# Mamba layer with experts beside it: expert outputs scattered to token order during the scan rows instead of gathered back at the end

## The chip, the cores and the metric

The kernel runs on one core of one Trainium2 chip, in one launch. The metric is the device time of that launch in microseconds, a median over runs; lower is better. The engines are named as in the profile: PE (TensorE), DVE (VectorE), ACT (ScalarE), POOL (GpSimd, whose queue also issues the indirect DMAs here) and SP (SyncE, which issues most plain DMAs). The kernel is written by hand with one instruction stream for each engine and semaphores between them, so nothing is reordered by a scheduler.

## The reference, cut to what matters

Two layers over `x` of 8 × 512 tokens of width 128, each of the form `x = x + s * silu(g)`, where `s` and `g` are made from the same layer norm of `x`:

```python
    s = _L0_attn_ref(xn, ...)          # recurrent fast-weight attention, 32 chunk steps
    g = _silu(_L0_ffn_ref(xn, ...))    # 8 gated experts, top 2
    x = x + s * g
    xn = _layernorm(x, axis=-1)
    s = _L1_attn_ref(xn, ...)          # selective state-space scan, d_inner 256, 16 states
    g = _silu(_L1_ffn_ref(xn, ...))    # 8 experts, top 2, capacity 640 rows each
    x = x + s * g
```

The experts of layer 1 take at most `C = 640` token rows each, in token order; the rest are dropped. A token has at most two outputs, each times its gate weight, added up:

```python
        xin = x_pad[idx]                                          # [E, C, d]
        h = jax.nn.relu(jnp.einsum('ecd,edh->ech', xin, w1) + b1[:, None, :])
        out = jnp.einsum('ech,ehd->ecd', h, w2) + b2[:, None, :]
        out = out * jnp.where(valid, tok_w, 0.0)[:, :, None]
        final = jnp.zeros((S + 1, d), xf.dtype).at[idx.reshape(-1)].add(out.reshape(-1, d))[:S]
```

## The kernel before, in words

**Layer 0** runs to about 800 us. Its 32 chunk steps hold the recurrence on DVE, and its own expert tiles run beside them; those outputs already go to a token-ordered DRAM array `y_tok` by indirect scatters on POOL (L727), after rows of `slots_x` that carry place and gate weight (`meta`), and are loaded plainly by SP afterwards (L589).

**Layer 1, the scan.** The 4096 tokens are 8 batch rows `c` of 512 (`row(c, s)` on every engine). In a row there are 16 state indices `n`, each for two halves `g` of the 256 channels. ACT makes the decays (`decays`, L1426), DVE multiplies the input into PSUM (`inject`, L1929) and runs the scan along 512 tokens (`scan`, L1938). The state is then multiplied by the row of C: the product. PE sums the products of the 16 indices by matmuls with an identity into PSUM bank 4 (half 0, `sum_g0`, L1039) and bank 5 (half 1, `sum_g1`, L1044). `finish` (L1905) multiplies the sums by the gate on DVE, and `out_proj` (L1065) projects them; ACT copies the result with `s1_copy` (L1465).

Who makes the products depends on the row. `own(c)` is true for rows 0 and 7: there DVE makes both (`own_products`, L1947 and L1949). In rows 1 to 6 POOL does (L766 for half 0, L777 for half 1). For half 1 POOL also adds seven pairs of products first (L781), so that PE needs 9 sums (`UNITS`) instead of 16. The states have two buffers, the products of half 0 four, those of half 1 three, so `scan` waits for the product of two indices earlier, and a product waits for the PE sums that free its buffer (`y0_used`, `y1_used`).

**Layer 1, the experts.** `dispatch(1)` on DVE makes a slot for each token and choice. POOL scatters the token rows to `slots_x1` by 64 indirect DMAs (L755), beside row 0 of the scan; after 48 of them it makes the deltas of row 1 (`delta_sum` L739, `delta_h` L743). Each expert is cut into 14 `piece`s (`PIECES`): 2 of transposes (L998), 8 of the first product (L1001), 2 of the second (L1006), 2 of transposes back (L1010); PE does a piece into bank 7, and ACT takes it out (L1359, L1362, L1366, L1373) before the next can start. `piece_units(c, n)` says which of the 112 pieces go to which index: 10 in row 1, 20 or 21 in rows 2 to 6 (so four or five indices of a row have two), none in row 7. PE does the first piece of an index ahead of its half-1 sums and the second at the end; ACT does both at the end of the same index, behind the decays. At the end of an expert ACT stores the 640 output rows to `slots_y1` (L1377) and loads the next-but-one expert.

**The end.** In row 7 POOL has no products. It waits for the eighth store and gathers the two expert rows of every token with 64 indirect DMAs (L801) into `K` (`y1_first`) and `xnT`, each 128 tokens. After the last `finish` ACT scales them by the gate weights (L1489), DVE adds the two (L1979), ACT takes the silu (L1500), DVE multiplies by `s` and adds to `x` (L1984, L1985), and SP stores (L660), in eight groups of four tiles in the order `LAST_ORDER`.

Of the kernel before, what the change touches and what calls it, by code (L numbers as in the profile page):

```python
# [13 lines left out]
P = 128  # L14
# [6 lines left out]
E = 8  # L21
# [86 lines left out]
def build(nc, d):  # L108
# [5 lines left out]
    with ExitStack() as ctx:  # L114
# [15 lines left out]
        slots_x1 = dram("slots_x1", [E * CAP, D])  # L130
        slots_y1 = dram("slots_y1", [E * CAP, D])
# [49 lines left out]
        sl_get = sb("sl_get", [P, 2, NT], I32)  # L181
# [243 lines left out]
        y1_gathered = [sem(f"y1_gathered{g}") for g in range(G4)]  # L425
        y1_scaled = sem("y1_scaled")
# [22 lines left out]
        LAST_ORDER = (0, 1, 4, 5, 6, 2, 3, 7)  # L449

        def own(c):

            return c in (0, LAST)

        def product(c, g, n):


            if n < 0:
                c, n = c - 1, n + NS
            if own(c):  # L460
                return (own_g0, own_g1)[g], (NS if c else 0) + n + 1
            return (yc_ready, yc_g1_ready)[g], (c - 1) * NS + n + 1

        UNITS = NS // 2 + 1

        def units(c):
            return NS if own(c) else UNITS

        def units_before(c):
            return NS + (c - 1) * UNITS if c else 0  # L470

        def unit_ready(c, u):


            if own(c):
                return product(c, 1, u)
            if u < UNITS - 2:
                return y_paired, (c - 1) * (UNITS - 2) + u + 1
            return product(c, 1, u + NS - UNITS)

        def piece_units(c, n):

            if own(c):
                return ()
            if c == 1:
                return (n - ROW1_START,) if n >= ROW1_START else ()
            twice = (2, 6, 9, 10, 11) if c <= 3 else (2, 6, 9, 11)
            q = NS - ROW1_START + (c - 2) * 20 + min(c - 2, 2) + n + sum(m < n for m in twice)
            return (q, q + 1) if n in twice else (q,)

        def expert_parts(e):

            k = e % 2
            return ((w_e1[k], d["w_e1"][e * P:(e + 1) * P, :]), (flat(w_e2[k]), d["w_e2"][:, e * FC * D:(e + 1) * FC * D]),
                    (xg1[k], slots_x1[e * CAP:(e + 1) * CAP, :].rearrange("(i p) c -> p i c", p=P)))
# [21 lines left out]
        def _(sp):  # L517
# [36 lines left out]

            sp.wait_ge(scattered, 16 * 2 * NT)
# [102 lines left out]
            for k, g in enumerate(LAST_ORDER):  # L658
                sp.wait_ge(out_ready, k + 1)
# [5 lines left out]
        def _(pool):  # L665
# [24 lines left out]
            for r in range(E * CAP // (4 * P)):  # L690
                pool.dma_start(slots_x1[r * 4 * P:(r + 1) * 4 * P, :].rearrange("(p i) c -> p i c", p=P),
                               pad[:, :, 0:D]).then_inc(zeroed, 16)
# [51 lines left out]

            pool.wait_ge(slots_ready, 2)
            pool.wait_ge(xn_ready, 2 * NT)
            for i in range(NT):
                if i == 3 * NT // 4:
                    for g in range(GD):
                        delta_sum(1, 1, g)  # L750
                    for g in range(GD):
                        delta_h(1, 1, g)
                for j in range(2):

                    pool.indirect_dma_start(out=slots_x1, out_offset=bass.IndirectOffsetOnAxis(ap=sl_put[:, j, i:i + 1], axis=0),  # L755
                                            in_=xn[:, i, :], in_offset=None, bounds_check=E * CAP - 1,
                                            oob_is_err=False).then_inc(scattered1, 16)

            def row(c, s):
                for n in range(NS):  # L760
# [7 lines left out]
                    u = n // 2 if n < NS - 2 else n - NS + UNITS  # L768
                    whole = n % 2 or n >= NS - 2
# [4 lines left out]
                    else:  # L774

                        since(pool, y_paired, (c - 1) * (UNITS - 2) + u)
                    pool.tensor_tensor(y, st_g1[:, n % 2, :], cn, ALU.mult).then_inc(yc_g1_ready, 1)  # L777
                    if n % 2 and n < NS - 2:
# [3 lines left out]
                    if n in (10, 11):  # L782
                        delta_sum(c + 1, 1 - s, n - 10)
                    if n in (12, 13):
                        delta_h(c + 1, 1 - s, n - 12)

            for c in range(1, LAST):
# [3 lines left out]
            pool.wait_ge(y1_stored, 16 * (E + 1))  # L791
            pool.wait_ge(inp_ps, B * 2 * GD)
            pool.wait_ge(scanned, LAST * GD * NS)
            pool.wait_ge(y0_used, LAST * NS)
            pool.wait_ge(y1_used, units_before(LAST))
            for g in LAST_ORDER:
                if g == 2:
                    pool.wait_ge(s1_ps, LAST)
                for i in range(4 * g, 4 * g + 4):
                    for j, dst in enumerate((y1_first, xnT[:].rearrange("p (i c) -> p i c", c=D))):  # L800
                        pool.indirect_dma_start(out=dst[:, i, :], out_offset=None, in_=slots_y1,  # L801
                                                in_offset=bass.IndirectOffsetOnAxis(ap=sl_get[:, j, i:i + 1], axis=0)
                                                ).then_inc(y1_gathered[g], 16)
# [3 lines left out]
        def _(pe):  # L807
# [244 lines left out]
            def last_sums(c, n):  # L1052

                if own(c):
                    sum_g1(c, NS - 2 + n)
                else:
                    for u in ((UNITS - 3, UNITS - 2), (UNITS - 1,))[n]:
                        sum_g1(c, u)
# [9 lines left out]
            def row(c, s):  # L1068
# [3 lines left out]
                pairs = {n: (n // 2 - 2,) for n in range(4, NS, 2)}  # L1072
                for n in range(NS):
# [7 lines left out]
                    if now:  # L1081
                        piece(now[0])
                    for u in (each if own(c) else pairs).get(n, ()):
                        sum_g1(c, u)
# [25 lines left out]
                    if len(now) == 2:  # L1110
                        piece(now[1])
# [25 lines left out]
        def _(act):  # L1137
# [4 lines left out]
            act.sem_inc(y1_stored, 16)  # L1142
# [124 lines left out]

            step(0, False, start=True)
# [83 lines left out]
            def piece(q):  # L1352
# [15 lines left out]
                else:  # L1368
                    w = min(4, CT - 4 * (p - 12))
                    if p == 12:  # L1370

                        act.wait_ge(y1_stored, 16 * (e + 1))
                    i = act.activation(yg1[:, 4 * (p - 12):4 * (p - 12) + w, :], bank[:, 0:w * D].rearrange("p (i c) -> p i c", c=D), ACT.Copy)  # L1373
                i.then_inc(moe_out, 1)
                if p == PIECES - 1:
                    act.wait_ge(moe_out, q + 1)
                    act.dma_start(slots_y1[e * CAP:(e + 1) * CAP, :].rearrange("(i p) c -> p i c", p=P), yg1).then_inc(y1_stored, 16)  # L1377
                    if e + 2 < E:
                        for dst, src in expert_parts(e + 2):
# [48 lines left out]
            def row(c, s):  # L1428
                t = 1 - s
                r, r2 = c + 1, c + 2  # L1430
                for n in range(NS):
# [4 lines left out]
                    if n == 4 and c:  # L1436
                        s1_copy(c - 1)
# [16 lines left out]
                    for q in piece_units(c, n):  # L1454
# [29 lines left out]
            def scale(g):  # L1484

                act.wait_ge(y1_gathered[g], 16 * 8)
                for j, dst in enumerate((y1_first, xnT[:].rearrange("p (i c) -> p i c", c=D))):
                    for i in range(4 * g, 4 * g + 4):
                        a = act.activation(dst[:, i, :], dst[:, i, :], ACT.Copy, scale=w12[:, j, i:i + 1])  # L1489
                a.then_inc(y1_scaled, 1)  # L1490

            for g in LAST_ORDER[:2]:
                scale(g)
# [544 lines left out]
```

## Time and profile before

| | us |
|---|---|
| median of three runs | 1470.47 (1465.73 to 1471.45) |
| time of the profiled execution | 1481.23 |
| its span | 1479.4 |
| busy in the span: PE, DVE | 984.2 (67%), 1269.7 (86%) |
| busy in the span: ACT, POOL | 706.4 (48%), 690.7 (47%) |
| row 0 of the layer 1 scan (first scan at 856.96) | 92.33, DVE busy 75.53 |
| rows 1 to 6 (949.29 to 1330.94) | 381.65 |
| row 7 (to the end of its last scan, 1445.97) | 115.03 |
| from there to the end | 33.43 |

A row of the scan is counted from its first scan to the first scan of the next. The timeline view gives start, duration, engine, line, operation, tiles, and in square brackets how long the engine had been idle and what ended that. Tile names are those of the memory: `K` and `xnT` are also the two halves of the gathered outputs, `LR` and `Q` the states of the two halves, `cv` the rows of B, `xn` and `O` the rows of C, `V` and `wd_a` decays, `ps` the PSUM banks.

### The profile page before, as it was taken

To read this page: it belongs to the slowest core of one execution; us is meant where nothing else is said; L and a number is where in the kernel's file an instruction comes from. 1 tells how busy PE (TensorE), PEld (TensorE's weight loads), DVE (VectorE), ACT (ScalarE), POOL (GpSimd) and SP (SyncE) were. 2 spreads that over 40 slices of the span, in tenths; PEclk is the share of its full clock that TensorE was granted. 3 is DMA by queue.
4 is the path that set the end of the run, shared out by engine and by line. 5 is a ranking of instruction groups with operands and counts; after the bars stand their busy time and mean duration, and the time that the engine had idled before them with its cause. 6 is when DMAs were issued, how large, how long until landed. Compare 5 with 4: busy or idle time off the path is not lost. (4 is left out here: it accounts for less than half of the span.)

```text
span 1479.4 us, 15825 instructions
## 1 busy us (share of the span) xinstructions
PE 984.2 (67%) x3548; PEld 571.7 (39%) x3549; DVE 1269.7 (86%) x2437; ACT 706.4 (48%) x1337; POOL 690.7 (47%) x628
## 2 busy tenths in 40 slices
PE   4670135877787777777436773798898788984442
PEld 2130123555555555555335421344444343432110
DVE  6768999999999999999999795999797878987465
ACT  3542212455554455555323452585766757682125
POOL 5003772223223222222110074898888778797720
PEclk9865556899999999999756785899999998997666
DMA  9992111000000000000423042364544445335421
GB/s 371 230 183 50 36 45 26 18 20 21 21 21 18 20 20 19 20 20 10 145 85 86 38 172 74 118 218 146 177 151 138 162 144 175 131 140 151 108 32 57
DMA packets 94434, 141.22 MB, mean 95 GB/s; under 512 B 22067, under 2 KB 66880, under 8 KB 89904
## 3 DMA queue, kind: packets, MB, share of 16 engines
q1 hardware_dynamic: 72784, 110.27, 24.8%
q0 software_dynamic: 10688, 22.67, 5.5%
q10 hardware_dynamic: 10912, 7.73, 1.8%
q8 instruction: 16, 0.26, 0.1%
q14 instruction: 34, 0.28, 0.1%
HBM read 108.02 MB, written 34.74 MB: 96 GB/s over the span
## 5 line engine op out<-in xcount | busy, mean ns | idle before, releaser
L1039 PE MATMUL ps<-Q,ident 128*128 128x512 f32 x256 | 151.6, 687 | 41.1 <-issue 23.9
L1929 DVE TENSOR_TENSOR ps<-ps,cv 128x512 f32<-128x512 f32 x256 | 163.0, 683 | 17.9 <-ACT ps L1461 17.9
L727 POOL DMA_INDIRECT y_tok<-xnT,meta x72 | 77.1, 1070 | 143.6 <-ACT xnT L1209 136.8
L704 POOL DMA_INDIRECT slots_x<-xn,sl_put x64 | 76.1, 1189 | 127.4 <-DVE sl_put L1585 108.2
L766 POOL TENSOR_TENSOR Q<-LR,xn 128x512 f32<-128x512 f32 x80 | 101.9, 1274 | 43.6 <-PE ps L1039 17.7
L878 PE MATMUL ps<-wd_a,xn 128*128 x576 | 95.4, 316 | 36.7 <-ACT xn L1203 36.7
L888 PE MATMUL ps<-x,ident 128*128 128x64 f32 x512 | 74.0, 298 | 61.3 <-issue 49.4
L511 POOL TENSOR_TENSOR x<-x 128x512 f32<-128x512 f32 x27 | 31.8, 1178 | 175.9 <-DVE x L1731 175.9
L755 POOL DMA_INDIRECT slots_x<-xn,sl_put x64 | 64.6, 1009 | 103.7 <-DVE sl_put L1598 84.6
L888 PEld LDWEIGHTS ps<-x,ident 128*128 128x128 f32 x512 | 73.4, 218 | 75.6 <-issue 72.1
L861 PE MATMUL ps<-wg_a,xnT 128*128 x144 | 93.5, 736 | 12.8 <-issue 11.1
L878 PEld LDWEIGHTS ps<-wd_a,xn 128*128 128x128 f32 x576 | 80.3, 216 | 50.2 <-issue 48.7
L1221 ACT ACTIVATE x<-x 128x128 f32<-128x128 f32 (+1 forms) x127 | 32.0, 277 | 135.5 <-DVE x L1755 54.5
L1039 PEld LDWEIGHTS ps<-Q,ident 128*128 128x128 f32 x256 | 50.6, 213 | 116.0 <-issue 80.1
L1938 DVE TENSOR_TENSOR_SCAN LR<-V,ps 128x512 f32<-128x512 f32 x64 | 77.6, 1212 | 20.6 <-ACT V L1426 20.6
L1044 PE MATMUL ps<-Q,ident 128*128 128x512 f32 x116 | 70.4, 697 | 28.8 <-issue 17.9
L868 PE MATMUL ps<-ident,xn 128*128 128x128 f32 x288 | 46.8, 287 | 58.3 <-DVE xn L1676 58.3
L896 PE MATMUL ps<-x,ident 128*128 128x128 f32 x256 | 43.4, 325 | 63.1 <-POOL x L511 31.5
L1938 DVE TENSOR_TENSOR_SCAN LR<-wd_a,ps 128x512 f32<-128x512 f32 x64 | 77.6, 1212 | 6.9 <-ACT wd_a L1426 4.3
L862 PE MATMUL ps<-wu_a,xnT 128*128 x144 | 80.9, 646 | 0.0
L1938 DVE TENSOR_TENSOR_SCAN Q<-wd_a,ps 128x512 f32<-128x512 f32 x64 | 76.5, 1195 | 0.0
L1938 DVE TENSOR_TENSOR_SCAN Q<-V,ps 128x512 f32<-128x512 f32 x64 | 76.5, 1195 | 0.0
(343 smaller groups left out, 2775.2 us busy)
## 6 DMA issues: line engine op xcount, KB each, us to landing
cv<-bc_scr SPq DMA_DIRECT2D x64, 512.0 KB
xn<-bc_scr SPq DMA_DIRECT2D x24, 1024.0 KB
O<-bc_scr SPq DMA_DIRECT2D x8, 1024.0 KB
qkv_scr<-cv SPq DMA_DIRECT2D x24, 256.0 KB, 6.3
slots_x<-O POOLq DMA_DIRECT2D x18, 260.0 KB, 8.6
xnT<-slots_x SPq DMA_DIRECT2D x72, 64.0 KB, 1.7
x<-in_x SPq DMA_DIRECT2D x8, 512.0 KB, 5.9
slots_x<-O POOLq DMA_DIRECT2D x10, 256.0 KB, 26.4
```

The lines of the kernel that those rows point to most:

```text
L704: pool.indirect_dma_start(out=slots_x, out_offset=bass.IndirectOffsetOnAxis(ap=sl_put[:, j, i:i + 1], axis=0), in_=xn_rows[:, i, :], in_of ...
L727: pool.indirect_dma_start(out=y_tok, out_offset=bass.IndirectOffsetOnAxis(ap=meta_bits[:, n, 0:1], axis=0), in_=yg[:, k, :], in_offset=Non ...
L755: pool.indirect_dma_start(out=slots_x1, out_offset=bass.IndirectOffsetOnAxis(ap=sl_put[:, j, i:i + 1], axis=0), in_=xn[:, i, :], in_offset ...
L766: pool.tensor_tensor(yc_g0[:, n % 4, :], st_g0[:, n % 2, :], cn, ALU.mult).then_inc(yc_ready, 1)
L861: pe.matmul(ps[:, 1 + 2 * k, :], xgT[:, k, :], wg_a[:, bass.ds(off, F)], start=True, stop=True).then_inc(gu_ps, 1)
L862: pe.matmul(ps[:, 2 + 2 * k, :], xgT[:, k, :], wu_a[:, bass.ds(off, F)], start=True, stop=True).then_inc(gu_ps, 1)
L878: m = pe.matmul(ps[:, 0, 0:D], hidT[:, k, f * P:(f + 1) * P], wd_a[:, bass.ds(off + f * D, D)], start=(f == 0), stop=(f == FC - 1))
L888: m = pe.matmul(ps[:, 7, 0:DI * CH], ident[:], PQ[:, e, :, :], start=(e == 0), stop=(e == HD - 1))
L1039: pe.matmul(ps[:, 4, :], ident[:], yc_g0[:, n % 4, :], start=(n == 0), stop=(n == NS - 1)).then_inc(y0_used, 1)
L1044: pe.matmul(ps[:, 5, :], ident[:], yo_g1[(units_before(c) + u) % 3], start=(u == 0), stop=(u == units(c) - 1)).then_inc(y1_used, 1)
L1929: tt(dBu(g), ps[:, 2 + g, :], b_rows[:, n % 4, :], ALU.mult).then_inc((inject0, b_used)[g], 1)
L1938: dve.tensor_tensor_scan(st(n, g), dA(k), dBu(g), 0.0, ALU.mult, ALU.add).then_inc(scanned, 1)
```

## The change

The expert outputs are no longer stored by slot and gathered; they are scattered to token order as each expert ends, and loaded plainly.

- `slots_x1` rows are 130 wide: 128 values, the row's place in `y_tok1`, and its gate weight. The scatter of the token rows runs over the first choices of all tiles, then the second; before each half POOL writes places (iota) and weights, and the second half waits until the first 32 have landed. The deltas of row 1 stay behind 48 scatters.
- `y_tok1` (8192 rows of 128) is zeroed by one SP DMA of 4 MB, early in layer 0; ACT waits for it before step 0. `meta` (5120 pieces of 8 bytes) is loaded once by SP behind the first experts.
- ACT scales an output row as it takes it out of PSUM (5 instructions an expert, before 2); its store is gone. POOL issues 40 indirect scatters, one an index, from the second index after the expert's last piece; the last five stand in row 7, indices 6 to 10.
- Only row 0 is `own`. In row 7 POOL makes the products and adds as in rows 1 to 6, and there are no deltas for a next row.
- POOL adds only three pairs a row (n = 0, 4, 8), so PE makes 13 half-1 sums in place of 9.
- Pieces: 19 in 16 indices throughout, up to row 7 n = 4; three indices of a row have two. PE does an index's last piece at its end; ACT takes that out one index later.
- The end: SP loads 8 × 512 KB from `y_tok1` once all scatters have landed. DVE adds the first four groups ahead of the last `finish`, POOL the other four behind its last product; ACT takes silus straight away; DVE's last loop is one multiply and one add for each group, in order, and only the last group waits for the last `s1_copy`.

Which rows, sums and pieces (all engines read these):

```diff
+        PAIRS = (0, 4, 8)
+        UNITS = [(n, n + 1) if n in PAIRS else (n,) for n in range(NS) if n - 1 not in PAIRS]
...
         def own(c):
 
-            return c in (0, LAST)
+            return c == 0
...
+        def pieces_until(at):
+            k = max(at - ROW1_START, 0)
+            return min(k + 3 * (k + 1) // 16, E * PIECES)
...
         def piece_units(c, n):
...
-            twice = (2, 6, 9, 10, 11) if c <= 3 else (2, 6, 9, 11)
...
+            at = (c - 1) * NS + n
+            return tuple(range(pieces_until(at), pieces_until(at + 1))) if at >= 0 else ()
+
+        SCATTERS = {}
+        for e in range(E):
+            at = next(a for a in range(B * NS) if pieces_until(a + 1) >= (e + 1) * PIECES)
+            for i in range(CT):
+                SCATTERS[at + 2 + i] = e, i
```

SP, in layer 0, behind the first experts, and at the end:

```diff
+            sp.wait_ge(pad_ready, 1)
+            sp.dma_start(y_tok1.rearrange("(i p) c -> p i c", p=P), bc(pad[:, 0, 0:D], 1, 2 * NT)).then_inc(y1_zeroed, 16)
...
+                sp.dma_start(meta[:, 0:E * CT, :], slots_x1[:, D:ROW].rearrange("(n p) c -> p n c", p=P)).then_inc(meta_loaded, 16)
...
+            sp.wait_ge(y1_stored, 16 * CT * E)
+            sp.wait_ge(s1_ps, LAST)
+            sp.wait_ge(inp_ps, B * 2 * GD)
+            sp.wait_ge(scanned, LAST * GD * NS)
+            for q in range(4):
+                for j, dst in enumerate((y1_first, xnT[:].rearrange("p (i c) -> p i c", c=D))):
+                    sp.dma_start(dst[:, 8 * q:8 * q + 8, :],
+                                 y_tok1[j * T:(j + 1) * T, :].rearrange("(i p) c -> p i c", p=P)[:, 8 * q:8 * q + 8, :]).then_inc(y1_loaded[q], 16)
```

POOL, the scatter of the token rows, that of the outputs, the end of an index, and the end:

```diff
+            for j in range(2):
+                if j:
+
+                    pool.wait_ge(scattered1, 16 * NT)
+                    o.mark(pool.iota(xn_id, [[P, NT]], base=T, channel_multiplier=1))
+                    o.link(pool.tensor_copy(xn_weight, w12[:, 1, :]))
+                for i in range(NT):
+                    if j and i == NT // 2:
...
+            def y1_scatter(e, i):
+
+                if i == 0:
+                    pool.wait_ge(moe_out, e * PIECES + PIECES)
...
+                pool.indirect_dma_start(out=y_tok1, out_offset=bass.IndirectOffsetOnAxis(ap=meta_bits[:, e * CT + i, 0:1], axis=0),
+                                        in_=yg1[:, i, :], in_offset=None, bounds_check=2 * T - 1,
+                                        oob_is_err=False).then_inc(y1_stored, 16)
...
+                    if (c - 1) * NS + n in SCATTERS:
+                        y1_scatter(*SCATTERS[(c - 1) * NS + n])
 
-            for c in range(1, LAST):
+            for c in range(1, B):
...
+            for g in range(4, G4):
+                y1, y2 = (flat(a)[:, g * 512:(g + 1) * 512] for a in (y1_first, xnT[:]))
+                pool.wait_ge(y1_loaded[g // 2], 32)
+                pool.tensor_tensor(y1, y1, y2, ALU.add).then_inc(mix_added, 1)
```

ACT, an output piece, and the end of an index:

```diff
+                    for i in range(4 * (p - 12), min(4 * (p - 12) + 4, CT)):
+                        at = (i % 4) * D
+                        i = act.activation(yg1[:, i, :], bank[:, at:at + D], ACT.Copy, scale=meta[:, e * CT + i, 1:2])
...
-                    for q in piece_units(c, n):
+                    if n != 4:
+                        for q in piece_units(c, n - 1)[-1:]:
+                            piece(q)
+                    for q in piece_units(c, n)[:-1]:
                         piece(q)
```

DVE, the end:

```diff
+            for g in range(4):
+                y1, y2 = (flat(a)[:, g * 512:(g + 1) * 512] for a in (y1_first, xnT[:]))
+                dve.wait_ge(y1_loaded[g // 2], 32)
+                tt(y1, y1, y2, ALU.add).then_inc(mix_ready, 1)
             finish(B - 1, 1)
```

**POOL, the end of row 6 and what follows.** `Q`, `seg` and `nrm` are product buffers, `y0_used` and `y1_used` the PE sums that free one. Before, row 7 brings only gathers:

```order
L766 TENSOR_TENSOR Q<-LR,xn 128x512 [waits y0_used,scanned]
L777 TENSOR_TENSOR seg<-Q,xn 128x512 [waits y1_used,scanned]
L766 TENSOR_TENSOR Q<-LR,xn 128x512 [waits y0_used,scanned]
L777 TENSOR_TENSOR Q<-Q,xn 128x512 [waits y1_used,scanned]
L801 DMA K<-slots_y1,sl_get 128x128 [waits y0_used,scanned,y1_used,inp_ps,y1_stored]
L801 DMA xnT<-slots_y1,sl_get 128x128
```

With the change, at the same place:

```order
L806 TENSOR_TENSOR Q<-LR,xn 128x512 [waits y0_used,scanned]
L817 TENSOR_TENSOR seg<-Q,xn 128x512 [waits y1_used,scanned]
L795 DMA y_tok1<-wd_a,meta 8192x128 [waits moe_out]
L806 TENSOR_TENSOR Q<-LR,xn 128x512 [waits y0_used,scanned]
L817 TENSOR_TENSOR Q<-Q,xn 128x512 [waits y1_used,scanned]
L795 DMA y_tok1<-wd_a,meta 8192x128
L806 TENSOR_TENSOR Q<-LR,xn 128x512 [waits y0_used,scanned,c_loaded0]
L817 TENSOR_TENSOR nrm<-Q,xn 128x512 [waits y_paired,scanned]
L795 DMA y_tok1<-wd_a,meta 8192x128
L806 TENSOR_TENSOR Q<-LR,xn 128x512 [waits y0_used,scanned]
L817 TENSOR_TENSOR Q<-Q,xn 128x512 [waits y1_used,scanned]
L821 TENSOR_TENSOR Q<-Q,nrm 128x512 [waits yc_g1_ready]
```

The 64 gathers in a burst are gone, and a scatter stands between the products of single indices instead, in row 7 as in the rows before it.

**PE, row 3, around the two inner products of a later row** (L1018, now L1051). Before:

```order
L1039 MATMUL ps<-Q,ident 128x512 [waits yc_ready]
L1001 MATMUL ps<-wd_a,wu_a 128x320 [waits moe_out]
L1044 MATMUL ps<-seg,ident 128x512 [waits y_paired]
L1018 MATMUL ps<-xnT,wg_a 128x512 [waits sp_ready]
L1018 MATMUL ps<-xnT,wg_a 128x511
L1018 MATMUL ps<-xnT,wg_a 128x510
L1018 MATMUL ps<-xnT,wg_a 128x509
L1039 MATMUL ps<-Q,ident 128x512 [waits yc_ready]
L1001 MATMUL ps<-wd_a,wu_a 128x320 [waits moe_out]
L1039 MATMUL ps<-Q,ident 128x512 [waits yc_ready]
L1001 MATMUL ps<-wd_a,wu_a 128x320 [waits moe_out]
L1044 MATMUL ps<-Q,ident 128x512 [waits y_paired]
```

With the change:

```order
L1072 MATMUL ps<-Q,ident 128x512 [waits yc_ready]
L1077 MATMUL ps<-Q,ident 128x512 [waits yc_g1_ready]
L1051 MATMUL ps<-xnT,wg_a 128x512 [waits sp_ready]
L1051 MATMUL ps<-xnT,wg_a 128x511
L1051 MATMUL ps<-xnT,wg_a 128x510
L1051 MATMUL ps<-xnT,wg_a 128x509
L1034 MATMUL ps<-wd_a,wu_a 128x320 [waits moe_out]
L1072 MATMUL ps<-Q,ident 128x512 [waits yc_ready]
L1077 MATMUL ps<-seg,ident 128x512 [waits yc_g1_ready]
L1034 MATMUL ps<-wd_a,wu_a 128x320 [waits moe_out]
L1072 MATMUL ps<-Q,ident 128x512 [waits yc_ready]
L1077 MATMUL ps<-Q,ident 128x512 [waits yc_g1_ready]
```

A half-1 sum (L1077, before L1044) now stands in these indices each time, and the piece (L1034, before L1001) has moved behind the sums and the inner products.

## Rows read from the trace of the kernel before

**Rows 1.** Stages row 7 and end: us, busy of PE, PEld, DVE, ACT, POOL; clock, DMA
```profile
1330.94:1445.97 115.03, 52.04 (x84) 18.83 (x84) 73.50 (x95) 24.57 (x45) 63.50 (x65) 0.68 0.43 94
1445.97:1479.40 33.43, 5.42 (x22) 2.55 (x20) 18.37 (x28) 20.27 (x58) 0.00 (x0) 0.65 0.22 63
```
**Rows 2.** Timeline of row 7: start us, us, engine, line, operation, idle before
```profile
1343.77 3.78 PE L1065 MATMUL ps<-wg_a,K 128*128 128x128 f32 x16 [10.34 <-DVE K L1905]
...
1351.45 0.60 ACT L1465 ACTIVATE O<-ps 128x512 f32<-128x512 f32 x1 [8.16 <-remote]
...
1418.20 0.69 DVE L1949 TENSOR_TENSOR Q<-Q,xn 128x512 f32<-128x512 f32 x1 [11.39 <-remote]
```
**Rows 3.** Timeline of DVE, the first scans of two indices in row 6
```profile
1295.98 1.21 DVE L1938 TENSOR_TENSOR_SCAN LR<-wd_a,ps 128x512 f32<-128x512 f32 x1
...
1299.40 1.21 DVE L1938 TENSOR_TENSOR_SCAN LR<-V,ps 128x512 f32<-128x512 f32 x1
```
**Rows 4.** Timeline of ACT and DVE after the last scan
```profile
1453.37 1.27 ACT L1489 ACTIVATE K<-K,w 128x128 f32<-128x128 f32 x4
...
1473.99 0.68 DVE L1984 TENSOR_TENSOR K<-K,O 128x512 f32<-128x512 f32 x1
...
1475.32 0.69 DVE L1984 TENSOR_TENSOR K<-K,O 128x512 f32<-128x512 f32 x1
```
**Rows 5.** DMA issues and landing: tiles, queue, count, KB each, us
```profile
xnT<-y_tok SPq DMA_DIRECT2D x4, 512.0 KB, 6.2
...
out_dram<-x SPq DMA_DIRECT2D x8, 256.0 KB, 2.3
...
meta<-slots_x SPq DMA_DIRECT2D x72, 1.0 KB, 1.8
```
**Rows 6.** Timeline of SP: first and last of layer 0's eight output loads
```profile
717.02 0.38 SPq L589 DMA_DIRECT2D xn<-y_tok  x1
...
725.57 1.61 SPq L589 DMA_DIRECT2D xnT<-y_tok  x1
```
**Rows 7.** Busy by stage, rows 1 to 6 of the scan as one stretch
```profile
949.29:1330.94 381.65, 326.54 (x908) 161.29 (x906) 337.44 (x398) 258.43 (x431) 322.03 (x260) 0.94 0.45 157
```
**Rows 8.** What DVE waited for in rows 1 to 6: us, times, longest
```profile
DVE LR L1938 <- ACT V L1426: 20.6, 7, 6.3
DVE ps L1929 <- ACT ps L1461: 16.6, 5, 5.9
DVE LR L1938 <- ACT wd_a L1426: 4.3, 4, 1.5
```
**Rows 9.** Groups of rows 1 to 6: busy us, mean ns, idle before, releasers
```profile
L766 POOL TENSOR_TENSOR Q<-LR,xn 128x512 f32<-128x512 f32 x80 | 101.9, 1274 | 43.6 <-PE ps L1039 17.7 <-issue 13.6 <-DVE LR L1938 12.2
...
L1039 PE MATMUL ps<-Q,ident 128*128 128x512 f32 x192 | 106.2, 648 | 11.0 <-ACT O L1465 10.6 <-POOL Q L766 0.4
...
L1001 PE MATMUL ps<-wd_a,wu_a 128*128 128x320 f32 x128 | 49.5, 470 | 17.2 <-ACT wu_a L1362 16.7 <-ACT wd_a L1359 0.6
...
L1362 ACT ACTIVATE wu_a<-ps,wg_a 128x320 f32<-128x320 f32 x64 | 33.3, 520 | 32.3 <-PE ps L1001 32.3
```
**Rows 10.** Timeline of POOL late in row 0
```profile
924.78 2.50 POOL L739 TENSOR_TENSOR gateT<-gateT,V 128x512 f32<-128x512 f32 x2 [13.42 <-ACT V L1416]
...
931.92 0.97 POOL L755 DMA_INDIRECT slots_x<-xn,sl_put  x1 [0.30 <-issue]
```
**Rows 11.** DMA landing of layer 0's expert rows, from the page
```profile
xnT<-slots_x SPq DMA_DIRECT2D x72, 64.0 KB, 1.7
```
**Rows 12.** Timeline of DVE before layer 0's first step
```profile
139.16 7.05 DVE L1622 TENSOR_REDUCE nrm<-xnT 128x512 f32<-128x4096 f32 x1 [3.68 <-ACT xnT L1179]
```
**Rows 13.** What DVE waited for beside layer 0's output scatters, 256 to 712
```profile
DVE Z L1761 <- ACT x L1221: 5.6, 12, 0.5
DVE Z L1684 <- ACT x L1221: 4.5, 5, 1.0
```
**Rows 14.** Those scatters, from the page's costliest groups
```profile
L727 POOL DMA_INDIRECT y_tok<-xnT,meta x72 | 77.1, 1070 | 143.6 <-ACT xnT L1209 136.8
```

More of the change, by code:

```diff
@@ L129, in build @@
         y_tok = dram("y_tok", [2 * T, D])
-        slots_x1 = dram("slots_x1", [E * CAP, D])
-        slots_y1 = dram("slots_y1", [E * CAP, D])
+        slots_x1 = dram("slots_x1", [E * CAP, ROW])
+        y_tok1 = dram("y_tok1", [2 * T, D])
         bc_scr = dram("bc_scr", [2 * 2 * NS, L])
@@ L424, in build @@
         y1_stored = sem("y1_stored")
-        y1_gathered = [sem(f"y1_gathered{g}") for g in range(G4)]
-        y1_scaled = sem("y1_scaled")
+        y1_zeroed = sem("y1_zeroed")
+        meta_loaded = sem("meta_loaded")
+        y1_loaded = [sem(f"y1_loaded{q}") for q in range(4)]
+        mix_added = sem("mix_added")
         own_g0 = sem("own_g0")
@@ L1052, in last_sums @@
             def last_sums(c, n):
[L1054 to L1058, printed above, removed]
+                for u in units_of(c, NS - 2 + n):
+                    sum_g1(c, u)
                 sum_g0(c, NS - 2 + n)
@@ L1080, in row @@
                         sum_g0(c, m)
-                    if now:
+                    if len(now) == 2:
                         piece(now[0])
-                    for u in (each if own(c) else pairs).get(n, ()):
-                        sum_g1(c, u)
+                    for m in each.get(n, ()):
+                        for u in units_of(c, m):
+                            sum_g1(c, u)
                     if n in (7, 9):
@@ L1109, in row @@
                             inner(r2, 1)
-                    if len(now) == 2:
-                        piece(now[1])
+                    if now:
+                        piece(now[-1])
             pe.wait_ge(w_cv_ready, 1)
@@ L1453, in row @@
                         taps1(r2, s, n // 15)
-                    for q in piece_units(c, n):
+                    if n != 4:
+                        for q in piece_units(c, n - 1)[-1:]:
+                            piece(q)
+                    for q in piece_units(c, n)[:-1]:
                         piece(q)
@@ L1482, in _, with mix @@
                 row(c, c % 2)
[L1484 to L1493, printed above, removed]
-            s1_copy(B - 1)
-            for k, g in enumerate(LAST_ORDER):
-                if k + 2 < G4:
-                    scale(LAST_ORDER[k + 2])
-                act.wait_ge(mix_ready, G4 + k + 1)
+            def mix(g):
+                if g < 4:
+                    act.wait_ge(mix_ready, G4 + g + 1)
+                else:
+                    act.wait_ge(mix_added, g - 3)
                 v = flat(y1_first)[:, g * 512:(g + 1) * 512]
                 act.activation(v, v, ACT.Silu).then_inc(mix_silu, 1)
+            for g in range(4):
+                mix(g)
+            s1_copy(B - 1)
+            for g in range(4, G4):
+                mix(g)
         @block.vector
```

120 lines of the change are left out of this document (49 added, 71 removed).

## The prediction

> **What bounds the kernel now.** I read the stages first (busy time of each engine between the scan's row starts), then the timeline where a stage is longer than its work, then the waits and the groups of instructions of the even stretch, then the DMAs.
>
> The stages show that the rows are unequal. Rows 1 to 6 take 381.65 us together [rows 7], 63.6 a row, with DVE busy 337.44, that is 56.2 a row. Row 7 takes 115.03 and DVE is busy only 73.50 of it [rows 1]: 41.5 us of idle DVE, and 17 us more work than a middle row, because DVE makes the products itself there. After the last scan come 33.43 us in which DVE works 18.37 and POOL nothing [rows 1].
>
> Why DVE idles in row 7 is seen in the timeline [rows 2]. PE ends `out_proj` (L1065) at 1347.55, but ACT, which has waited for it, starts its copy at 1351.45, 3.9 us later, and the profile names no engine for the wait. DVE's products (L1949) wait the same way for a buffer that PE has long freed, once 11.39 us; seven such waits make the 41.5. All of them lie while POOL issues its 64 gathers (L801), one after the other from 1334 to 1417 us, and they stop within 8 us of the last one. In row 0, beside the 64 scatters of the token rows, the same kind of wait stands. In rows 1 to 6, where POOL issues none, DVE waits for ACT alone: 20.6, 16.6 and 4.3 us [rows 8]. So I read it this way: under a long burst of indirect DMAs, PE's completions reach the other engines late. That is an inference from where the waits lie; no row shows the mechanism.
>
> Rows 1 to 6 are close to balance. DVE is busy 337, PE 326.5, POOL 322 of 381.65 us [rows 7]. ACT is far from full (258) but stands at the wrong places: it idles 32.3 us before the pieces' L1362 for PE [rows 9], and DVE's decays queue behind that.
>
> **The change part by part**, against the profiled execution (1481.23 us, 10.76 above the median; I scale the result by 1470.47/1481.23 = 0.9927).
>
> *Row 7.* The gathers leave, and with them, by the reading above, the 41.5 us of idle DVE. The products go to POOL. DVE is left with a middle row's work, 56.2. An index then goes at 3.42 us, the distance of two scans in row 6 [rows 3]; 16 × 3.42 + 1.3 for `finish` gives 56.0, the same. POOL has 32 products and 3 adds of 1.274 [rows 9] and 5 scatters of 1.27 (0.97 and the 0.30 gap [rows 10]), together 51, below DVE. The pieces run only to index 4 and there is no next row to prepare, so I add no waits: 115.0 − 56.2 = **−58.8**. With a middle row's waits (63.6) it would be −51.4.
>
> *The end.* Gone: ACT's scaling, 2 × 1.17 a group, which sets the pace of 2.86 a group (the first of them took 1.27 with its own pipeline end [rows 4]), and half of DVE's adds lie before `finish`. New: behind the last scan two POOL products (2.6) and a PE sum (1.1), beside which DVE makes its four adds; `finish` 1.3; eight groups at 1.33, the distance of two L1984 once nothing is awaited [rows 4], 10.6; 2.7 from DVE's last instruction to the end as now, most of it the store's 2.3 [rows 5]. Sum 18.3, 33.4 − 18.3 = **−15.1**. What covers the new 4 MB of loads: the same eight loads in layer 0 were issued between 717.02 and 725.57 [rows 6] and the last landed 6.2 later [rows 5], 14.8 us in all. They can start when the scatter of index 10 has landed, five indices (17 us) before the last scan's end plus some 5 for POOL's lag and the landing: from 12 before to 3 after it, in quarters. DVE's four adds need the first half, 5 us before it. Without that cover it is the fifth rival.
>
> *Rows 1 to 6, the added work.* PE: 4 half-1 sums more in each row, 24, at 1.1 us (106.2 us for 96 sums of half 0 [rows 9]) = +26.5; some six pieces move to row 7, at 0.77 (49.5 us for 64 [rows 9]) = −4.6: +21.9. POOL: 24 adds less, 24 × 1.274 = −30.6; 35 scatters × 1.27 = +44.5: +13.9. ACT: three scalings more an expert, off the path. The scatter waits for ACT's last piece of the expert, which stands two indices earlier; behind it in POOL's queue stand the next products, for which DVE's scan two indices later waits.
>
> *Rows 1 to 6, the loosened coupling.* ACT now takes an index's last piece behind the next index's decays, so that PE has a whole index for it. What can come back is DVE's 41.5 us of waits for ACT [rows 8]. Bounds: all of it back and the added work hidden, −41.5; nothing back and all added work on the path, +35.8. PE has 55 us idle in these rows and POOL 60, so I take half of the waits as gained (−21) and half of the work as paid (+18), which is within the error of **0**.
>
> *Scatter of the token rows, row 0.* The first 32 scatters must land before the second half: one pause of some 4 us with iota and copy. POOL now idles 13.42 before the deltas [rows 10], which comes behind the same 48 scatters as before, so the pause is hidden there. A pause may let late completions through: **−2** (bounds −10, part of the 16.8 us that DVE idles in row 0, and +6, if the last 16 scatters and the first experts come later).
>
> *The `meta` load.* 5120 pieces of 8 bytes on SP, in row 1, ahead of rows of B and C. Of the trace's own loads, 128 pieces of 8 bytes land in 1.8 us [rows 5], 128 of 512 bytes in 1.7 [rows 11]: a small piece costs as much as a large one. From the 8192 pieces of 14.8 us above, 5120 take 9.2. DVE has B rows for two indices ahead, 6.8 us, so between 0 and 9.2 I take **+3**.
>
> The Trainium skill (DMA: Bandwidth & Descriptors, Specifications) says that below 512 bytes a transfer falls short of line rate because the engine reads, modifies and writes. By that rule small pieces would cost more than large ones; taking them as twice as dear is an estimate of mine, it makes 18.5 us of this load, and the sum would be 9 worse at most. The trace's 1.8 beside 1.7 speaks against it at 128 pieces; nothing here shows 5120.
>
> *The zeroing of `y_tok1`.* 8192 pieces, 14.8 us by the same rows, beside layer 0's start. ACT's heads are waited for by DVE with an idle of only 3.68 [rows 12], and the DMA engines are busy there: **0**, bounds 0 and +5.
>
> `dispatch(1)` loses two small DVE operations: nothing.
>
> Sum: −58.8 − 15.1 + 0 − 2 + 3 + 0 = −72.9. Span 1406.5, its time 1408.3, times 0.9927: **1398** for the median.
>
> **The rivals.**
>
> *A. The added work is all paid.* PE and POOL are as full as DVE in the middle rows, and DVE's waits move from ACT to POOL's products. +35.8 in place of 0: sum −37.1, **1434**. For it: three engines over 84% in one stretch. Against: hardly any of DVE's waits are for POOL now. 0.15.
>
> *B. The scatters do to rows 2 to 7 what the burst did to row 7 (slower).* If PE's completions are late behind a single scatter as they are in the burst, an index with a scatter goes like an index of row 7: 115.03/16 = 7.2, less DVE's products (17.3/16 = 1.1), 2.7 more than 3.42. 40 × 2.7 = +107: sum +34, **1504**. It decides from 72.9/40 = 1.8 us a scatter on. Against: 72 single scatters beside layer 0's steps (L727 [rows 14]), and DVE waits there 5.6 and 4.5 us in all, both for ACT [rows 13]. 0.03.
>
> *C. Row 7's idle has another cause* (its C rows, its PE sums), and the change doesn't remove it: +41.5, **1439**. For it: some of the waits are named "remote" or "issue", not a DMA. Against: the row's last 20 us, with no gathers, have no waits. 0.07.
>
> *D. The decoupling gives everything back:* −41.5, **1357**. 0.07.
>
> *E. The final loads start only at the last scan's end,* through a late last scatter. The first half is then there 7.4 after it rather than before, `finish` starts 5 later (8.7, not 3.7): +5, **1403**. 0.08.
>
> **How the numbers follow.** The forecast has 0.58; its own range is 1383 to 1415, from row 7's −51.4, the `meta` load, the zeroing and the scatter's bounds. A, C, D, E and B have 0.15, 0.07, 0.07, 0.08, 0.03; 0.02 is left for a mixture near no change. The range 1375 to 1436 takes in A and E and leaves out B, C and most of D. A difference under 0.5% (7.4 us: 1463 to 1478) can't be told from none. Faster than that are the forecast, A, C, D and E: 0.95; same 0.02; slower B, 0.03.
>
> **What would show it.** Row 7, from its first scan to the end of its last, in 54 to 64 us with no wait of DVE over 3 us that names no engine. From the last scan to the end 17 to 21 us, DVE's last instructions at 1.33 a group without gaps. Rows 1 to 6 in 360 to 400 us, POOL busy about 336 and PE about 348 in them; if DVE's waits there now name POOL's L806, rival A holds. The `meta` load behind the first experts within 10 us, with no DVE wait on B rows over 3. The step most likely to be off is the zero for rows 1 to 6, a difference of two terms of 20. Wrong altogether would be a row 7 still over 90 us, or DVE waits of 2 us behind each scatter.

## The result and the profile after

The changed kernel takes 1415.73 us in the median (1406.19 to 1421.39), the kernel before 1471.94 beside it: a ratio of 0.9606, 95% interval 0.9570 to 0.9642, so 56 us less. The forecast of 1398 was 18 us too low: inside the range of 1375 to 1436, and 0.7 us above the 1383 to 1415 that the prediction gave its own sum, without the rivals. The profiled execution took 1412.39 us, its span is 1410.2.

Busy time by stage, in the changed kernel (stretch, us, then busy us and count of PE, PEld, DVE, ACT, POOL, then clock, DMA share and GB/s): row 0, rows 1 to 6, row 7, the end. The second and the last two answer to [rows 7] and [rows 1].

```profile
858.23:950.80 92.57, 55.28 (x96) 20.28 (x95) 75.54 (x97) 40.20 (x60) 62.27 (x62) 0.76 0.34 106
...
950.80:1333.57 382.77, 329.82 (x927) 159.41 (x926) 338.41 (x397) 260.14 (x446) 323.75 (x268) 0.96 0.46 157
...
1333.57:1388.74 55.17, 43.20 (x108) 17.76 (x107) 55.10 (x65) 23.62 (x39) 51.56 (x43) 0.94 0.52 175
1388.74:1410.20 21.46, 4.29 (x21) 2.54 (x20) 18.46 (x23) 5.19 (x9) 8.12 (x6) 0.79 0.54 157
```

Profile against profile, the forecast stands beside this:

| stage | forecast | measured |
|---|---|---|
| row 7, 115.03 to 55.17 | −58.8 | −59.9 |
| the end, 33.43 to 21.46 | −15.1 | −12.0 |
| rows 1 to 6 with the `meta` load, 381.65 to 382.77 | +3 | +1.1 |
| row 0, 92.33 to 92.57 | −2 | +0.2 |
| before the first scan, 856.96 to 858.23 | 0 | +1.3 |
| sum | −72.9 | −69.2 |

In row 7 the reader sees DVE busy 55.10 of 55.17 us: no wait is left inside it (1.2 us for POOL lie just ahead of its first scan). The rows of the end show where 3 us of the forecast are missing. Timeline of the changed kernel behind the last scan:

```profile
1388.66 5.89 DVE L2006 TENSOR_TENSOR K<-K,xnT 128x512 f32<-128x512 f32 x4
1388.93 1.72 POOL L817 TENSOR_TENSOR Q<-Q,xn 128x512 f32<-128x512 f32 x1
...
1390.69 6.21 POOL L836 TENSOR_TENSOR K<-K,xnT 128x512 f32<-128x512 f32 x4
...
1391.66 1.02 PE L1072 MATMUL ps<-Q,ident 128*128 128x512 f32 x2
...
1394.47 1.27 DVE L1937 TENSOR_TENSOR gateT<-gateT,ps 128x512 f32<-128x512 f32 x2
...
1395.66 1.79 DVE L2016 TENSOR_TENSOR K<-K,wproj 128x512 f32<-128x512 f32 x1
```

PE's last sum is done at 1392.7, 3.9 us behind the last scan, close to the 3.7 of the forecast. But DVE's four adds, which the forecast hid in these 3.7 us, take 5.89, and `finish` (L1937) stands behind them: 2.0 us lost. DVE's first multiply (L2016) takes 1.79 us in place of the 0.69 of the later ones: the other 1.1. These adds and this multiply run while POOL does tensor work of its own, the last product and then its four adds (6.21 us). The Trainium skill (SBUF — State Buffer, Who interferes with whom) says that DVE and GpSimd share a read interface, and that a DVE instruction with two inputs in SBUF contends for it with a GpSimd instruction that reads SBUF. That fits: 1.47 us an add here, 0.69 for the same shape once POOL is done.

In rows 1 to 6 DVE's waits have hardly changed in sum, 42.9 us for 44.0: 35.5 for ACT (41.5 before), 4.4 for PE's sums (none before) and 2.8 for POOL (2.5). Waits of DVE there (us, times, longest); they answer to [rows 8]:

```profile
DVE ps L1961 <- ACT ps L1499: 18.9, 4, 7.2
DVE LR L1970 <- ACT V L1458: 13.6, 6, 4.2
DVE LR L1970 <- ACT wd_a L1458: 3.0, 3, 1.1
DVE gateT L1937 <- PE ps L1072: 2.9, 1, 2.9
DVE LR L1970 <- POOL Q L806: 1.9, 2, 1.3
```

The largest wait, for `dh_copy` (L1499), ACT's copy of the next row's delta products into PSUM, stands where it stood: at the start of a row. The two bulk transfers landed like this (DMA issues: queue, count, KB, us to landing):

```profile
y_tok<-O SPq DMA_DIRECT2D x1, 4096.0 KB, 18.1
...
meta<-slots_x SPq DMA_DIRECT2D x1, 40.0 KB, 8.7
```

The 5120 pieces of 8 bytes took 8.7 us, 1.7 ns a piece; the 8192 pieces of 512 bytes at the start 18.1 beside other traffic. DVE waited for a row of B once, 0.2 us. The rule that the prediction weighed (the Trainium skill, DMA: Bandwidth & Descriptors, Specifications: read, modify and write below 512 bytes) would have made 18.5 of it by the estimate there; the measurement decides for 8.7, close to the 9.2 from the large pieces.

### The profile page after: what moved, and what is told of

The parts are those of the page before. It is cut to its first block and busy times, and to the rows that moved or that the text cites. A ratio compares the mean times of both kernels' runs of the same rounds, so it can differ in the third digit from the quotient of the medians.

```text
span 1410.2 us, 15886 instructions
## 1 busy us (share of the span) xinstructions
PE 989.3 (70%) x3590; PEld 575.8 (41%) x3591; DVE 1252.1 (89%) x2399; ACT 692.5 (49%) x1297; POOL 685.6 (49%) x623
## 5 line engine op out<-in xcount | busy, mean ns | idle before, releaser
L727 POOL DMA_INDIRECT slots_x<-xn,sl_put x64 | 76.1, 1188 | 127.3 <-DVE sl_put L1620 108.1
L806 POOL TENSOR_TENSOR Q<-LR,xn 128x512 f32<-128x512 f32 x96 | 122.8, 1280 | 26.8 <-PE ps L1072 12.5
L911 PE MATMUL ps<-wd_a,xn 128*128 x576 | 101.6, 330 | 36.7 <-ACT xn L1232 36.7
L911 PEld LDWEIGHTS ps<-wd_a,xn 128*128 128x128 f32 x576 | 85.6, 228 | 50.5 <-issue 49.1
L894 PE MATMUL ps<-wg_a,xnT 128*128 x144 | 98.8, 775 | 10.6 <-issue 9.4
L921 PEld LDWEIGHTS ps<-x,ident 128*128 128x128 f32 x512 | 73.3, 218 | 75.6 <-DVE x L518 50.3
L895 PE MATMUL ps<-wu_a,xnT 128*128 x144 | 85.4, 679 | 0.0
L1077 PE MATMUL ps<-Q,ident 128*128 128x512 f32 x144 | 79.9, 642 | 6.0 <-POOL Q L817 4.2
L1224 ACT ACTIVATE xnT<-ps 128x128 f32<-128x128 f32 x72 | 19.6, 272 | 126.5 <-PE ps L887 126.3
L929 PEld LDWEIGHTS ps<-x,ident 128*128 128x128 f32 x256 | 43.0, 241 | 83.3 <-POOL x L523 32.2
## 6 DMA issues: line engine op xcount, KB each, us to landing
y_tok<-O SPq DMA_DIRECT2D x1, 4096.0 KB, 18.1
```

What stands on the lines that cost most here:

```text
L727: pool.indirect_dma_start(out=slots_x, out_offset=bass.IndirectOffsetOnAxis(ap=sl_put[:, j, i:i + 1], axis=0), in_=xn_rows[:, i, :], in_of ...
L806: pool.tensor_tensor(yc_g0[:, n % 4, :], st_g0[:, n % 2, :], cn, ALU.mult).then_inc(yc_ready, 1)
L894: pe.matmul(ps[:, 1 + 2 * k, :], xgT[:, k, :], wg_a[:, bass.ds(off, F)], start=True, stop=True).then_inc(gu_ps, 1)
L895: pe.matmul(ps[:, 2 + 2 * k, :], xgT[:, k, :], wu_a[:, bass.ds(off, F)], start=True, stop=True).then_inc(gu_ps, 1)
L911: m = pe.matmul(ps[:, 0, 0:D], hidT[:, k, f * P:(f + 1) * P], wd_a[:, bass.ds(off + f * D, D)], start=(f == 0), stop=(f == FC - 1))
L921: m = pe.matmul(ps[:, 7, 0:DI * CH], ident[:], PQ[:, e, :, :], start=(e == 0), stop=(e == HD - 1))
```

## The experiments

All ratios are against the kernel before in the same call; stages are from each run's profile. "The control" is the changed kernel.

**Row 7: the burst, or DVE's own products?** `own7` is the changed kernel with row 7's products given back to DVE; its last five scatters then stand in one short burst behind row 6:

```diff
-            return c == 0
+            return c in (0, LAST)
```

> The changed kernel with DVE making row 7's products again; its last five output scatters then stand in a short burst after row 6. If the burst of gathers caused the 41.5 us of idle DVE, row 7 takes DVE's work alone, about 73 us against 55.2 in the changed kernel, with no unnamed wait of DVE over 3 us after the five scatters: +18 us, a time near 1433. If DVE's own products or its C rows caused the idle (rival C), row 7 takes 100 us or more and the time is near 1460 or above.

Row 7 and the end of `own7`:

```profile
1336.45:1412.53 76.08, 50.68 (x113) 20.68 (x113) 75.33 (x94) 24.05 (x39) 15.79 (x13) 0.85 0.45 143
1412.53:1430.80 18.27, 5.36 (x22) 2.64 (x20) 15.25 (x24) 5.11 (x9) 0.00 (x0) 0.78 0.40 115
```

Row 7 took 76.08 us, and DVE was idle for 0.8 of it. Ratio 0.9679 (0.9638 to 0.9720), 1432.08 us. So the products are worth 21 us and the other 39 of row 7's 60 us went with the gathers; rival C falls.

**Half the gathers, in a burst and spread.** `g32` and `g32_paced` change the kernel before. Both leave out the gathers of each token's second output; `g32_paced` also spreads the 32 that are left over row 7:

```diff
                 for i in range(4 * g, 4 * g + 4):
+                    pool.wait_ge(own_g1, NS + 1 + (4 * LAST_ORDER.index(g) + i % 4) // 2)
-                    for j, dst in enumerate((y1_first, xnT[:].rearrange("p (i c) -> p i c", c=D))):
+                    for j, dst in enumerate((y1_first,)):
```

(The wait stands in the paced one alone.)

> The kernel before with half of row 7's gathers (the 32 of the first choice; the second output of a token is left out, what stands in its place is old data), still in one burst, some 40 us. Burst theory: DVE's late waits fill only the first half of row 7, row 7 takes 90 to 98 us against 115. If the idle has nothing to do with the gathers it stays at 115.

> The same 32 gathers (the second output of a token is left out), two behind each index of row 7 in place of one burst: POOL then issues for 2.5 us and pauses for 2.1. If it is the unbroken burst that makes PE's completions late, row 7 falls to DVE's work, 74 to 78 us. If every gather costs its share (41.5/64 = 0.65 us), it equals the run with 32 in a burst, 90 to 98.

Row 7 by stage, `g32` and then `g32_paced`:

```profile
1334.12:1420.51 86.39, 46.15 (x85) 17.52 (x84) 73.11 (x95) 24.57 (x45) 32.30 (x32) 0.76 0.37 101
```

```profile
1329.36:1405.30 75.94, 45.85 (x84) 18.34 (x84) 72.92 (x95) 24.57 (x45) 28.26 (x30) 0.75 0.37 112
```

The same gathers, moved apart, leave 3.0 us of idle DVE in place of 13.3. Ratios 0.9821 (0.9748 to 0.9894) and 0.9774 (0.9712 to 0.9836): the times do not part, the stages do. The burst of 32 cost less than expected: 13.3 us against 41.5 for 64. The idle time grows faster than the number of gathers, so no fixed share for each gather describes it.

**Rows 1 to 6: the pieces' place.** `act_same` puts PE's first piece ahead of the half-1 sums again, and ACT takes every piece out in its own index:

```diff
-                    if n != 4:
-                        for q in piece_units(c, n - 1)[-1:]:
-                            piece(q)
-                    for q in piece_units(c, n)[:-1]:
+                    for q in piece_units(c, n):
                         piece(q)
```

> The changed kernel with the pieces' old place: PE does an index's first piece ahead of the half-1 sums, ACT takes every piece out in the same index. Theory: DVE's waits in rows 1 to 6 belong to the preparation of the next row (softplus, delta, dh copy), not to the pieces, so rows 1 to 6 stay within 378 to 388 us (382.8 in the changed kernel) and the time within 5 us. Rival (the prediction's reading): the later place gave back some 20 us of DVE's waits for ACT, and this kernel loses them again: rows 1 to 6 near 400 us.

Rows 1 to 6 took 389.16 us, DVE's waits for ACT 46.9 against 35.5. The control's two profiles gave 382.77 and 387.05 there, so the later place is worth 2 to 6 us at most, which is hardly more than two profiles of one kernel differ (4 us), and not 20. Ratio 0.9589 (0.9551 to 0.9627), not to be told from the control's.

**Rows 1 to 6: the added sums.** `pairs7` has `PAIRS = (0, 2, 4, 6, 8, 10, 12)`.

> The changed kernel with seven added pairs a row as before: POOL makes 28 adds more in rows 1 to 7 (+36 us), PE 28 sums fewer (-31 us). If POOL is now an engine that sets the rows, rows 1 to 6 grow by 20 us or more and DVE waits for POOL's products; if the waits of the next row's preparation set them, rows 1 to 6 stay within 5 us of 382.8, and row 7, where POOL has 51.6 us of 55.2, grows by up to 5.

Rows 1 to 6 took 380.62 us with POOL busy 356.00 in them (control 323.75), row 7 56.15; DVE waited 6.6 us for POOL's L806. Ratio 0.9546 (0.9505 to 0.9586). The four sums more on PE bought nothing that this can show.

**The cost of a scatter.** `scat2` adds to each scatter a second one into `y_twin`, an array that nothing reads.

> The changed kernel with each of the 40 output scatters issued twice, the second to an array that nothing reads. If a single scatter costs nothing beyond POOL's 1.17 us and POOL has room, rows 1 to 6 grow by less than 8 us and row 7 by less than 4. If a scatter holds PE's completions as the burst did (rival B), each extra one costs 1.8 us or more: +70 us.

Rows 1 to 6 grew by 15.8 us to 398.56, row 7 by 6.7 to 61.85: 22.5 us for 40, 0.56 each. Against the control's second profile (387.05 and 55.18) it is 18.2 us, 0.45 each. The ratio is 0.9686 (0.9646 to 0.9725), 1431.73 us. Both expectations missed: the growth is about twice what the first allowed, and far below rival B's. What DVE waits for in rows 1 to 6 of `scat2`:

```profile
DVE LR L1974 <- POOL Q L810: 31.3, 20, 2.7
DVE ps L1965 <- ACT ps L1503: 8.7, 4, 3.4
```

POOL is busy 356.09 us there, as in `pairs7`, whose rows 1 to 6 are 18 us shorter. POOL's work was the same in sum, but two scatters and two products in each of five indices in a row (4.8 us for an index of 3.4) outrun the buffers; an add in every second index does not.

**The end: adds on PE.** `tailpe` lets PE add each group by two identity matmuls into bank 6 or 7, and ACT takes the silu from there:

```diff
+                for k, a in enumerate((y1_first, xnT[:])):
+                    m = pe.matmul(ps[:, 6 + g % 2, :], ident[:], flat(a)[:, g * 512:(g + 1) * 512], start=(k == 0), stop=(k == 1))
```

> The changed kernel with the eight final adds made by PE (two identity matmuls a group into banks 6 and 7, ACT takes the silu from there) instead of four on DVE and four on POOL. If the tail misses its 18.3 us because DVE's adds and POOL's ran at the same time (1.47 us an add on DVE, 0.60 alone), the last finish starts at 3.9 in place of 5.8 us behind the last scan and the tail takes 18 to 19 us against 21.5. If the loads were what held the adds, the tail stays at 21 or more.

`finish` started 3.6 us behind the last scan, 2.1 earlier than in the control: the adds on two engines had held it, not the loads. But the end took 23.9 us. A group of two sums takes PE 1.72 us, more than DVE's 1.33, so DVE waited 0.3 us for each and 2.1 behind `out_proj`. Ratio 0.9622 (0.9567 to 0.9676): no gain.

That POOL's work is what made DVE's adds slow, and not the loads, `own7` shows:

```profile
1399.19 0.68 DVE L1982 TENSOR_TENSOR Q<-Q,xn 128x512 f32<-128x512 f32 x1
...
1403.33 5.80 POOL L837 TENSOR_TENSOR K<-K,xnT 128x512 f32<-128x512 f32 x4 [37.03 <-DMA xnT<-y_tok]
1403.81 1.75 DVE L1982 TENSOR_TENSOR seg<-Q,xn 128x512 f32<-128x512 f32 x1
...
1413.77 2.49 DVE L2007 TENSOR_TENSOR K<-K,xnT 128x512 f32<-128x512 f32 x4
```

SP issues the loads there from 1389.96 to 1401.8. A product of DVE takes 0.68 us beside them while POOL is idle, and 1.75 beside POOL's adds. POOL is done before the last scan ends; DVE's four adds then take 2.49 us, and the end takes 18.27, the 18.3 of the forecast.

**Row 0 and its pause.** Six kernels whose row 0 has the same code took 92.6, 92.4, 92.2, 86.3, 81.2 and 80.8 us there. They differ in the pause of POOL before its second 32 scatters. Changed kernel:

```profile
893.41 0.19 POOL L776 IOTA xn<- 128x32 int32 x1 [1.21 <-DMA slots_x<-xn,sl_put]
...
918.53 0.69 ACT L1437 ACTIVATE V<-ps,wg_a 128x512 f32<-128x512 f32 x1 [18.84 <-remote]
```

`pairs7`, the same two lines:

```profile
893.37 0.69 ACT L1437 ACTIVATE V<-ps,wg_a 128x512 f32<-128x512 f32 x1 [2.05 <-remote]
...
893.46 0.18 POOL L776 IOTA xn<- 128x32 int32 x1 [3.58 <-DMA slots_x<-xn,sl_put]
```

Where the pause lasted 3.4 or 3.6 us (the rows of 80.8 and 81.2), PE's late completions arrived in it and no long wait came after; at 1.2 us (the three rows of 92) ACT waited 18.84 to 19.55 more, and at 1.6 us (86.3) 11.91. What sets the length of the pause is not shown. I tried two ways to make the completions certain to get through. `row0_paced` holds the scatters in eight blocks:

```diff
+                    if (j * NT + i) % 8 == 0 and j * NT + i:
+                        pool.wait_ge(scanned, 5 * ((j * NT + i) // 8))
-                    if j and i == NT // 2:
+                    if j and i == NT // 4:
```

> The changed kernel with row 0's 64 scatters of token rows in eight blocks of eight, each block held until the scan has gone two and a half indices further, and row 1's deltas behind the 40th instead of the 48th. If the pauses let PE's completions through, row 0 falls from 92.6 towards DVE's 75.5, by 8 to 15 us; the first experts come 5 to 10 us later, which may cost rows 1 and 2 up to 8. If pauses of 3 us do not help, row 0 stays over 88 and the time is the same or worse.

Row 0 fell to 76.44, DVE's work. But the last scatters then stood in POOL's queue ahead of row 1's products, DVE waited 15.3 us for the first of them, and row 1 took 75.05: together 151.5 against 148.8. Ratio 0.9590 (0.9543 to 0.9637), no gain.

`flush` makes the one pause last until a product of PE has arrived:

```diff
                     pool.wait_ge(scattered1, 16 * NT)
+                    pool.wait_ge(dl_ps, GD + 1)
```

> The changed kernel, where POOL's pause before the second half of row 0's scatters also lasts until PE's first delta product of row 1 (index 7) has arrived. If a pause that outlasts the late completions clears them for the rest of the row, row 0 takes 80 to 84 us in each execution, the spread of the runs narrows, and the median is 5 to 10 us under the control's. If the late completions come back in the second half, row 0 stays over 88 and the longer pause costs up to 5 us.

> The changed kernel once more, unchanged, as a control. Row 0 took 92.6, 92.4 and 92.2 us in three profiles of kernels whose row 0 has the same code, 86.3, 81.2 and 80.8 in three others. If row 0 has two outcomes by chance (the pause before the second half lets the late completions through, or ends too early), this profile lies near one of them, 80 to 82 or 92 to 93, and the runs spread over some 10 us.

The pause took 4.7 us in `flush` and row 0 79.98 (DVE's late waits 0.9 us in all). In the control it took 86.12, after a pause of 1.2 us: neither of the two outcomes expected, but one between them. The times are 1408.91 and 1410.30 us, ratios 0.9578 (0.9527 to 0.9629) and 0.9592 (0.9543 to 0.9642): rows 1 to 6 took 391.84 and 387.05, so most of what row 0 gives is lost in the rows behind it. The expected 5 to 10 us were not there, and the runs spread by 7 us, the control's by 6.

**A row's start.** `flush_dh` is `flush` with `dh_copy` moved forward in ACT's queue:

```diff
+                    if c < LAST and n == NS - 2:
+                        for g in range(GD):
+                            dh_copy(r, t, g)
                     if n + 2 < NS:
                         decays(c, s, n + 2)
...
-                    if c < LAST and n == NS - 1:
-                        for g in range(GD):
-                            dh_copy(r, t, g)
```

> The same, and ACT copies the next row's delta times h into PSUM (dh_copy) at the head of index 14 instead of behind the decays and pieces of index 15. If DVE's 18.9 us of waits at the row starts belong to that copy's place in ACT's queue, rows 1 to 6 fall by 8 to 15 us below 382.8 and the waits of L1961 for ACT shrink to under 8. If POOL's delta products themselves come late, nothing changes; if ACT now blocks its decays behind the copy, rows grow by up to 5.

1400.51 us (1399.81 to 1403.61), ratio 0.9527 (0.9479 to 0.9576), 9.8 us under the control's median on the same chip, and no run of one reaches those of the other: the fastest version here. Rows 1 to 6 of `flush`, by stage and then by DVE's wait for the copy:

```profile
938.03:1329.87 391.84, 335.34 (x926) 163.06 (x925) 339.34 (x398) 260.26 (x446) 326.80 (x272) 0.94 0.45 153
```

```profile
DVE ps L1962 <- ACT ps L1500: 21.2, 5, 7.2
```

The same two of `flush_dh`:

```profile
936.83:1318.91 382.08, 324.49 (x919) 157.76 (x918) 339.75 (x397) 258.38 (x443) 326.25 (x271) 0.97 0.46 157
```

```profile
DVE ps L1962 <- ACT ps L1500: 5.2, 2, 3.0
```

The wait loses 16.0 us and the rows 9.8. Below the 382.8 that the expectation named they do not fall; but rows 0 to 6 together take 461.9 us, in `flush` 471.8, in the control 473.2.

**A second profile of the kernel before.**

> The kernel before once more, unchanged, for a second profile. The profiled execution on which the prediction rests was 10.8 us over the median of its runs. If an execution's length varies where completions come late, row 7 of this profile differs from 115.0 by several us (to about 105) while rows 1 to 6 repeat within 1 us, and the excess of the first profile lay in row 7, so that the change removed it altogether rather than in proportion. If rows 0 to 7 all repeat, the excess lies in layer 0, where the change does nothing.

Its profiled execution took 1480.79 us, with rows 0 and 7 at 91.87 and 115.70 and the first scan at 857.58; all its runs lie between 1464.6 and 1481.6. The two profiles repeat within 1 us in layer 0, row 0 and row 7, so neither expectation holds. Both are of long executions, and nothing in them shows where the shorter ones save time.

## Why the prediction was right, and where it was not

*Row 7, −58.8.* Right in size and in cause. The gathers' burst made the idle time (`own7`, `g32_paced`), and POOL had room for products and five scatters. `own7` splits the gain into 39.0 us for the gathers and 20.9 for the products, where the prediction had 41.5 and 17.3. How the burst delays PE's completions, the prediction left open, and it stays open.

*The end, −15.1.* 3.1 us too much. The step that failed is "two POOL products (2.6) and a PE sum (1.1), beside which DVE makes its four adds": it took the adds as free beside POOL, and they took 5.89 us, which cost 2.0; the first multiply, also beside POOL, cost the other 1.1. With POOL out of the way the end took 18.27 us (`own7`). The loads were hidden as forecast; rival E did not come.

*Rows 1 to 6, 0.* The number held by luck, its making did not. "What can come back is DVE's 41.5 us of waits for ACT" put those waits down to the pieces. The loosened pieces gave 6 us at most (`act_same`), while moving one copy at the row's start took 16.0 us from the waits (`flush_dh`): a large part of them belongs to the preparation of the next row. And the added work, +18 in the sum, cost little: the sums nothing that showed in the time (`pairs7`), and DVE's waits grew by 4.4 us for PE and 0.3 for POOL. PE's busy time in these rows rose by 3.3 us, where the prediction had +21.9. What the forty scatters cost by themselves was not measured; a second forty cost 0.45 to 0.56 us each (`scat2`), through POOL's products and not through late completions. Two errors of 10 to 20 us cancelled. Rival A did not come, and neither did B's 2.7 us a scatter.

*The scatter of the token rows, −2.* A pause does let late completions through, but what it is worth differs between executions of the same code: nothing in the first profile, 6 us in the control's second, some 11 in the two where it lasts 3.4 and 3.6 us.

*The `meta` load, +3.* It cost DVE 0.2 us at most in this profile, although its 8.7 us to landing are longer than the two indices of cover (6.8 us): what stood behind it in the queue came in time all the same.

*From the profile to the median, times 0.9927.* This step made most of the miss. The sum is 3.7 us off against the profile, but the median moved by 56.2 in the ten runs, and by 65.0 in the control's. I took the profiled execution of before, 10.8 us over the three runs shown, as slow in proportion, after as before. The profiled executions of the changed kernel came out 3.3 and 3.7 us under their medians, those of before 9.3 and 7.3 over theirs. The outcome of row 0 varies between executions, which accounts for part of the spread; why before's profiles lie high stays open, since no profile of one of its shorter executions exists.

## What to carry to other kernels

When an engine waits for a completion that its producer's row shows as long done, look for a long unbroken run of indirect DMAs beside it; here halving it took 28 us of idle time away, and spreading what was left another 10, where the queue that issues it had the time. Before putting a wait down to a neighbour, follow it to its place in the row: waits that recur at one index can belong to what is prepared there. And a time scaled from one execution carries that execution's luck, so a spread of 1% between runs belongs into the range, not into the factor.

## What the runs showed of the hardware

- Late completions of PE under a burst of indirect DMAs: 64 gathers at 1.25 us cost DVE 41.5 us of waiting, 32 of them 13.3, 32 in pairs with pauses of mostly 2.4 us 3.0. Under the 64 scatters of row 0 a pause of 3.4 to 4.7 us in the middle cleared them (row 0 in 80 to 81 us), one of 1.2 did not (86 to 93). What holds the completions back is not shown.
- DVE adds with both inputs in SBUF took 1.47 us beside POOL's tensor work, 0.69 once POOL was done; a product of the same shape took 0.68 beside plain loads into SBUF with POOL idle, 1.75 beside POOL's adds.
- A load of 5120 pieces of 8 bytes landed in 8.7 us, and in 8.3 to 8.7 in the nine other profiles that have it.
